# Stacks sent out side by side, a second expert layer in tiles, and a shorter three-part split, in a two-slot network kernel

**Profile.** One profiled execution on the slowest core, in us unless ns is written; L12 is line 12 of the kernel. 1 busy time (PEld: TensorE's weight loads), 2 busy tenths in 40 slices (PEclk: granted clock), 3 DMA queues, 4 the chain that ended last, 5 costly groups with the idle time before them and its releaser, 6 DMA issues.

```text
span 5474.8 us, 64106 instructions
## 1 busy us (share of the span) xinstructions
PE 4175.0 (76%) x23372; PEld 2124.6 (39%) x23372; DVE 3708.9 (68%) x8799; ACT 2574.6 (47%) x3557; POOL 950.7 (17%) x413
## 2 busy tenths in 40 slices
PE   4568787967887688689679579677978677888769
PEld 2224444424353245335226225424424334344316
DVE  6998866355878777734877887744487998653442
ACT  3334254555753353473454363153666542544364
POOL 2541000000522210000330240000044340000000
PEclk8788888978897799788889779777989897888689
DMA  3320212111312301201320320211122122110210
GB/s 141 99 73 29 43 23 44 23 24 38 92 32 66 74 23 34 54 2 26 84 63 5 93 75 1 46 31 34 23 67 66 62 66 39 23 31 15 44 24 5
DMA packets 138953, 251.62 MB, mean 46 GB/s; under 512 B 18320, under 2 KB 60304, under 8 KB 132112
## 3 DMA queue, kind: packets, MB, share of 16 engines
q1 hardware_dynamic: 138640, 247.53, 17.6%
HBM read 214.82 MB, written 32.64 MB: 45 GB/s over the span
## 4 chain that ended last, share of the span: by engine, by line
PE 46%; DVE 31%; ACT 10%; issue 6%; DMA 3%; POOL 3%; SPq 1%; DVEq 0%; POOLq 0%; ACTq 0%
PE bank L1875 7%; PE bank L1885 7%; ACT arena L1762 5%; PE bank L1711 5%; DVE arena L833 4%; PE bank L796 3%; PE bank L1685 3%; DVE arena L1626 3%; PE bank L1059 3%; PE bank L1069 3%; DVE bank L825 2%; POOL arena L842 2%; DVE arena L1588 2%; PE bank L1607 2%; ACT arena L1616 1%
## 5 line engine op out<-in xcount | busy, mean ns | idle before, releaser
L842 POOL TENSOR_TENSOR arena<-arena 128x1024 f32<-128x1024 f32 x256 | 761.9, 2978 | 985.6 <-DVE arena L833 938.4
L1762 ACT ACTIVATE arena<-bank 128x1024 f32<-128x1024 f32 (+3 forms) x768 | 693.7, 920 | 404.9 <-PE bank L1685 263.9
L796 PE MATMUL bank<-arena,consts 128*128 128x512 f32 x1024 | 583.1, 702 | 217.0 <-POOL arena L842 216.3
L531 POOL TENSOR_TENSOR small<-small,mhalf 128x4 f32<-128x4 f32 x120 | 130.6, 1089 | 3483.7 <-DVE small L514 3483.3
L833 DVE TENSOR_TENSOR_SCAN arena<-arena,bank 128x1024 f32<-128x1024 f32 x256 | 583.9, 2283 | 17.5 <-ACT arena L811 6.5
L1896 ACT ACTIVATE arena<-bank,weights 128x512 f32<-128x512 f32 x512 | 349.0, 688 | 405.0 <-PE bank L1875 395.7
L1875 PE MATMUL bank<-arena,weights 128*128 128x512 f32 x1024 | 504.6, 614 | 12.7 <-ACT arena L1896 12.5
L1885 PEld LDWEIGHTS bank<-weights,arena 128*128 128x128 f32 x4096 | 478.6, 193 | 64.6 <-issue 63.3
L811 ACT ACTIVATE arena<-arena,weights 128x511 f32<-128x511 f32 x512 | 339.0, 714 | 342.0 <-DVE arena L833 293.9
L1626 DVE CUSTOM_DVE_ANT_0 arena<-bank,arena 128x256 f32<-128x256 f32 x1024 | 374.1, 421 | 175.4 <-ACT arena L1616 174.8
L1885 PE MATMUL bank<-weights,arena 128*128 128x128 f32 x4096 | 483.1, 276 | 9.3 <-DVE arena L1909 9.1
(11 more groups left out here) (287 smaller groups left out, 6287.4 us busy)
## 6 DMA issues: line engine op xcount, KB each, us to landing
arena<-rows_dram SPq DMA_DIRECT2D x512, 256.0 KB, 3.3
parts<-arena SPq DMA_DIRECT2D x128, 192.0 KB, 4.1
arena<-parts SPq DMA_DIRECT2D x128, 192.0 KB
arena<-parts SPq DMA_DIRECT2D x128, 128.0 KB
arena<-in_tables SPq DMA_DIRECT2D x32, 256.0 KB, 2.9
arena<-parts SPq DMA_DIRECT2D x128, 64.0 KB
weights<-in_wts SPq DMA_DIRECT2D x1, 7644.0 KB, 27.7
diffs<-arena SPq DMA_DIRECT2D x32, 96.0 KB, 6.1
```

What stands on the lines that cost most here:

```text
L796: last = pe.matmul(bank(s, 2 + h)[:, :], I, BX(s, n)[:, h, :], start=n == 0, stop=n == NS - 1)
L842: g.tensor_tensor(BX(s, n), BX(s, n), CB(s, n).unsqueeze(1).to_broadcast([P, 2, T]), ALU.mult).then_inc(c.raises("state_c"), 1)
L1762: a.activation(quad_probs(s, kt, two, n), both_banks(s, 0, n), ACT.Exp, scale=SCORE_SCALE).then_inc(c.drains(1), 1)
```

**Timings so far.**

| | before |
|---|---|
| median time, 3 runs | 5476.81 us (5476.56 to 5487.6) |
| profiled execution, its own time | 5476.56 us |
| its span in the trace | 5474.8 us |
| TensorE matmul (PE) busy | 4175.0 us, 76% |
| VectorE (DVE) busy | 3708.9 us, 68% |
| ScalarE (ACT) busy | 2574.6 us, 47% |
| GpSimd (POOL) busy | 950.7 us, 17% |
| mean granted TensorE clock | 0.843 of full |

**Reference program.**

```python
x = x + mamba(norm(x))            # two directions
x = x + experts0(norm(x))
x = x + linear_attention(x)
x = x + experts0(norm(x))
x = x + retention(x)              # 16 heads of width 8
x = x + experts1(norm(x))         # full attention, then 8 experts of width 512
x = x + latent_attention(norm(x)) # causal
x = x + experts1(norm(x))
# in experts1, all eight experts are computed for every token:
for e in range(8):
    h = gelu(out1 * msk @ We1[e] + be1[e]); acc = acc + (h @ We2[e] + be2[e]) * gate
# retention and attention begin with
scores = einsum('bhqd,bhkd->bhqk', q, k)
```

**Patch.** The split into three parts writes its last part straight from the subtraction. The sync engine's stage sends out q's and k's parts before it waits for a landing, and sends the differences ahead of k's stack. The second expert layer is issued as tiles (0, 1), (2) and (3) after the first layer's matmuls 1, 2 and 3. The five TURNS strings are new; that of TensorE has 4725 entries for 4501, the others are as long as before.

```diff
-    "stack": {"ones": 1, "parts_out": 64, "stacked": 16 * 4 * len(RUNS)},
+    "stack": {"ones": 1, "q_out": 32, "k_out": 32, "stacked": 16 * 4 * len(RUNS)},
...
             c.link(v.tensor_copy(parts[1], rest))
-            c.link(v.tensor_tensor(rest, rest, parts[1], ALU.subtract))
-            return v.tensor_copy(parts[2], rest)
+            return v.tensor_tensor(parts[2], rest, parts[1], ALU.subtract)
...
+        def q_stack_y(c, s):
+            yield
+            nc.sync.wait_ge(c.sem("q_parts"), c.past("q_parts"))
+            parts_out(c, three(s, QP), parts_dram[s][0], "q_out")
+            yield
+            nc.sync.wait_ge(c.sem("k_parts"), c.past("k_parts"))
+            parts_out(c, three(s, KP), parts_dram[s][1], "k_out")
+            yield
+            nc.sync.wait_ge(c.sem("q_out"), c.nth("q_out", 32))
+            gather_stack(c, parts_dram[s][0], stacks(s, QS), False)
+
+        def k_stack_y(c, s):
+            yield
+            nc.sync.wait_ge(c.sem("k_out"), c.nth("k_out", 32))
+            yield
+            nc.sync.wait_ge(c.sem("ones"), c.nth("ones"))
+            gather_stack(c, parts_dram[s][1], stacks(s, KS), True)
+
+        def stack_y(c, s, arg):
+            yield from q_stack_y(c, s)
+            yield from k_stack_y(c, s)
+
+        def stack_diff_y(c, s, arg):
+            yield from q_stack_y(c, s)
+            yield
+            nc.sync.wait_ge(c.sem("diff_parts"), c.past("diff_parts"))
+            parts_out(c, diff_parts(s), diff_dram[s], "diff_out")
+            yield from k_stack_y(c, s)
+            yield
+            nc.sync.wait_ge(c.sem("diff_out"), c.nth("diff_out", 32))
+            gather_stack(c, diff_dram[s], stack_d(s), True)
...
-            a.wait_ge(c.sem("parts_out"), c.past("parts_out"))
+            a.wait_ge(c.sem("q_out"), c.past("q_out"))
+            a.wait_ge(c.sem("k_out"), c.past("k_out"))
...
                 pe.matmul(bank(s, j % 2)[:, :], w("We1", e * H1 + j * P, P), ar(s, OT1, T), start=True, stop=True).then_inc(c.fills(j % 2), 1)
-            if e:
-                yield from moe1_second(c, s, e - 1)
+                if e and j:
+                    yield
+                    if j == 1:
+                        pe.wait_ge(c.drained(1), c.fill_past(1))
+                        pe.wait_ge(c.drained(2), c.fill_before(2))
+                    last = moe1_tiles(s, e - 1, ((), (0, 1), (2,), (3,))[j])
+                    if j == 3:
+                        last.then_inc(c.fills(2), 1)
```

More of the change, by code:

```diff
@@ L150 @@
[L150 to L153, removed]
@@ new lines @@
+        "111011100111100011001101100011111111111000010111000001110010010000101100000101000111110000100100100001011111001111000000"
+        "011101000001000000000000001000001000010000000000000000000111100001000010101000001001000001111000001000001011010000101010"
+        "100000000000000111001111111111111111101100000001101110111111111110000000000000000100111000000000010000111000110011110000"
+        "001111111000001011011011010100111001010110010101100101011001010110010101100101010000100110110101001001000100000111011111"
@@ new lines @@
+        "111110010000000000000001111101110111101101011101101101101101010111111010100011010101111111111111100000110101001011010100"
+        "101011001001010110010101010110010100001110111000000000001111101011001101101101101100110110110011011011011011001001000001"
+        "101010111011011011111011011111111011001001100010000100011000010001000010001100101001010000001010000000011101000110011111"
+        "111111111111111111111111111111111111111111111",
+    "vector":
+        "101110011011111101100111111110011000100000001100100000000000010011000011001000000110010000001100100000011001100110000111"
+        "100011011111111001100111111111111011001100110000110011000001100110000001100110000000000001000010000100001000011100100000"
+        "000110001110011101011001011000000000000000000110001111000001111000000111100000000001100110000000000110011000000110000110"
+        "011011110000110110011000011110011011110110000000010010010000101110001100010010000110011000110110011100000010000100000000"
+        "000000111100001110111110111111011111111100000000001011111101111110011011111101111001001000100000011110001000110001111001"
+        "110010100000101101101111111111100011010011101100111100110011110011001111001100111100110011110011001111001100011111111111"
+        "111111111111011111111111111111110111110001100101110001111101100111111100111111110011111110011111111110000000000000000000"
+        "000001001000000000000001001100110010001010100001110001111111111111111111111111111110110111111111010011100110111010000000"
+        "111111111111100000000000000000000000000000010000111111011111101110001110011011110010111100000000000001100001101111110110"
+        "101101111100000000000000000000000000000001000000000000000000100000000000000000011100011010010011001000000110000110000000"
+        "011000000000000000011000000000000001100000000001100001100011010000010110100001001100000000001011110001111000001110000001"
+        "111000000111100000011110000001111000000111100000011111111111111001100110111101101111000011011000000111001011101000000001"
+        "000000000111100011110000011100000011110000001111000011000000110000001100110000001111111100001100110111100000000000000001"
+        "111111111110000110001100000011000110000001110101110010100100010110110111111111111100001100100111001100111100110011110011"
+        "001111001100111100110011110011001110011111111111111111111101111110111111111111111000111001111111110111111110111101111110"
+        "111111111111111111111011111111111110011100111111111111111111111100110011110011111110000000110110111111000011011001100110"
+        "011011011111111111100000000000000000000000000000000001101111110111000000010000000111100001100000011000000011000000110011"
+        "110010100100001111111111111111111111111111110111111111111111110000000110001111110111111001100001110011111100111111001100"
+        "001101111110110011011111000000000000000000000000000000000100000000000000001000000000000000010011000101000011101000000000"
+        "000000000000000010000001100000000000000110000000000000000001100000001100011000000000000011000001111000100000000000000100"
+        "010001000000010000001001100000000000101111011111111111000011011001100011011110011011110110111111111111111111111111111100"
+        "001110001000111010000011111000111111111110000011110000001111000000111100000011110000001111000000111100000011111111111100"
+        "001111011011011110000000100101010100110101111101101100110001000100011000110001100010011100111101111101100011110110111101"
+        "101111111111111111110011001001001001001000011001100100100100100110010000111111111111111111111111111111111111111111111111"
+        "111111111111111111111011101111111111111010011000111111101110111011111111111011100111111110000110011111111001111111001100"
+        "110110110110110111110000000000000000000000000000000000100000000000001111011101110000000000100001111000110000001100000001"
+        "100000001100111100110010000011111111111111111111111111111111110111111111111100000001000111111101111111001001100111110011"
+        "111001111100110000101111110110011011110000000000000000000000000000010000000000000000000010000000000000000001110001101000"
+        "101100100011000000110000000000011000000000000000011000000000000110000000011000000111110000101010100011010000000010010010"
+        "011001011100110100000111100000011110000001111000110001100000011110000001111000000111111110000111111110110110111100001101"
+        "100000011100101110100000000100100100110100111001101000001111000000111100000011110000001111111111111111111100000011111111"
+        "111111111111000000111000000110011011010101101111111100111111100000001110011111011111101111111111111110001110011111100111"
+        "000111000110001000100010001100111100101101110100011010011111111111110110011001000011010011101100111100110011110011001111"
+        "001100111100110011110001111111111111111111111111110111111111111110111111111111110001001011000111111100011111111110011111"
+        "110011111111001111111110000000000000000000000001001000000000000001001100110010010101000000001111111111111111111111111111"
+        "111110011111111111111111111111011011110111110000000000001000000000001000000000001001100011001000011111111111111111111111"
+        "11110111111111111011100000001001000001110011100110010000000111111111111111111",
@@ new lines @@
+    "scalar":
+        "000000000000000101011011110110101110101010010010011110000001001001001010100100000000001111110101111111011100000100010000"
+        "100000000001000000000010000000011010110100010000001000100000000000000000000000000001111111111111111110111100101111111111"
+        "110111011010110100101010011010011100111001100111001100111001100111001100111001100111000001000000010001000010011000000000"
+        "000000000001000000000000010100000000000000001101001011101101100110110110110001110110110011011011000100011111111111101111"
```

(95 more changed lines are left out.)

154 lines of the change are left out of this document (42 added, 112 removed).

**Effect.** Change in run time: -1.4%.

| | before | after |
|---|---|---|
| median time | 5481.85 us (5476.56 to 5487.6, 4 runs) | 5409.35 us (5390.92 to 5415.37, 4 runs) |
| ratio to before | 1 | 0.9862 (95%: 0.9834 to 0.989) |
| profiled execution, its own time | 5476.56 us | 5390.92 us |
| its span in the trace | 5474.8 us | 5389.1 us |
| TensorE (PE) matmul busy, and the rest of the span | 4175.0 us, 1299.8 us | 4186.9 us, 1202.2 us |

A forecast was written before the change was run, and what follows sets the result against it. The prediction took a handover between engines, not one engine, to hold the kernel. Split 15 us, stacks 20 us and expert-layer cut 5 to 10 us gave 40 to 45 us off 5476.8: 5435 us, 8 in 10 between 5375 and 5500.

The forecast's parts named there:

- The split: VectorE's 120 three-part splits: one 330 ns instruction less each, 40 us in all, a third to half on the path: 15 us.
- the chain's shares: Chain that ended last, where the change acts: TensorE holds 46%, VectorE 31%, read as a handover between engines.
- The stacks: DMA queue's landings of q, k and differences: about half of 228.7 and 83.2 us waits overlapped, 20 us of path.
- The cut of the second expert layer: TensorE's 112 blocks of 32 matmuls: cutting lets the other slot in 1 to 2 us earlier; 5 to 10 us gain.
- The new order being taken as about as good as the old: Order of work on the engines: assumed about as good as before, with no gain or loss in the sum.
- The prediction's way to the slower side: TensorE: 336 pieces each expose a 193 ns weight load, or order adds waits: 65 us more, 5540 us; slower overall 0.24.

**Why the prediction was right, and where not.**

**The outcome and its cause.** It was forecast that the kernel becomes faster by 40 to 45 us, to 5435 us; it became faster by 72.5 us, to 5409 us. The direction was right. The main cause is not one of the three edits but the order of work laid for them: with the same edits under the old order (111 of 112 expert layers cut) the kernel took 5503 us, ratio to before 1.0032, and with the new order 5409 us, ratio 0.9862. The order makes 93 us between the two (1.70% of 5482 us). Nor is it the order alone: under the code of before it took 5715 us. The whole gain comes only from the two together.

Put one after the other, in shares of the time before (5482 us): stacks under the old order -0.14%, 8 us; the split on top of them -0.43%, 24 us; the cut on top of both +0.89%, 49 us lost; the new order on top of all -1.70%, 93 us. By the means of the runs that is a gain of 76 us, by the medians 72.5 us. These shares belong to this sequence of steps: with the order first, the order costs 233 us and the edits bring 306 us.

That the time came out inside the range and on the right side is in part luck. Of the four steps, the two that measured most stood in the sum as a small gain (the cut, 5 to 10 us) and as nothing (the order); they measured 49 us of loss and 93 us of gain, and mostly cancel. The prediction also took the chain's shares (TensorE 46%, VectorE 31%) for the place where the change acts; they are shares of the whole span and don't say what holds the stages that it touches.

**The split** was put at 15 us of the path, from 40 us of VectorE. It measured 24 us under the old order, 0.43% of the time, with 10 to 37 us as its interval: the mechanism was right, and the 15 us are not contradicted.

**The stacks** were put at 20 us: about half of 312 us of waits for landings would be overlapped, and the other slot's work covers most of it anyway. Nearly all of the waits went (49 us are left), and yet with the stacks alone the kernel became faster by only 8 us. That the waits were covered was right, more so than assumed, and the rows point to the fixed order as the reason: with the stacks alone a slot sends its differences 6.0 us earlier in the first expert block, and its row maxima come 6.0 us later after them. Under the new order the landings do count: putting the landings back one at a time cost 174 us there, of which 99 us are seen in one wait: all 16 stages of row maxima then began with TensorE waiting for the differences (130.6 us, for 31.9 us).

**The cut of the second expert layer** was priced at 5 to 10 us of gain. This is the first step that failed: on top of the other two edits, under the old order, it costs 49 us (35 to 63 us). The waits that it was to fill in the other slot stayed (188.5 us for VectorE before the row maxima, 185.0 us with the block). Where the 49 us go is in part open. TensorE waited 14.7 us longer for VectorE to empty the bank that the early tiles fill (23.6 us for 8.9 us). Gelu waited 496.9 us for the first layer instead of 395.4 us, where tiles stand ahead of the matmuls that feed it; that this wait of ScalarE costs the kernel time is not shown. The prediction's way to the slower side, 336 smaller pieces that each expose a switch of weights, points to something that is there (loads of weights waited 159 us for their issue instead of 63 us), but no run gives its share, and the traced executions of the two kernels lie only 25 us apart.

**"The new order being taken as about as good as the old"** is the second step that failed, and the larger one. No term of the sum stood for it, and it holds the largest. With the same edits, TensorE's idle time falls from 1313.8 us under the old order to 1202.2 us under the new one, by 111.6 us, and two places make up most of it. Before the row maxima the idle time falls by 50.0 us: the wait for VectorE from 188.5 to 110.7 us, while a new wait of 31.9 us for the differences comes in. In the mamba block, which no edit touches, the wait for GpSimd falls by 48.6 us (224.8 to 176.2 us). In the stretch where the first can be seen best, a slot's row maxima start when their differences land, at 846 us, while the other slot is in its experts, and pieces of about 1 us of these stand between them; under the old order most of them ran after those experts had ended, with gaps of 1.5 to 3.3 us. The same order under the old code lowers both waits too (140.6 us for VectorE, 192.9 us for GpSimd), but there the row maxima wait 142.0 us for the differences, and the kernel is slow: the order pays with landings that come early enough for it. The rows show where TensorE stands less; how the 93 us divide among the stages is not shown, since no run moved one stage alone.

**What stays open.** Whether an order as well laid for the uncut layer would reach the same time. With the second layer put back as one block under the new order the kernel took 5534 us, but that order was laid for tiles; two orders laid anew, one for each form, took 5627 and 5615 us, both so far from the best that a difference of 13 us with overlapping intervals decides nothing.

**What to carry to other kernels.**

Where each engine's order over two streams is fixed in the program, an edit and the order are one change: a shorter transfer or a finer piece is worth what the order lets follow it, and it can cost under the order that was laid for the old pieces (here the second layer in tiles cost 49 us). Look, stage by stage, whether the time gained ahead of a fixed place is lost behind it again. And an experiment that puts one part back under the new order measures how badly that part fits (124 us for the second layer as one block and 174 us for the landings one at a time, against a whole gain of 72.5 us), not what it brought; the steps have to be built up from the old order as well.

**What the runs showed of the hardware.**

A load of ScalarE's tables took 1283 ns in every row. The new order has 281 of them for 204, and though ScalarE is busy for only 50% of the span, they were not free: in the chain that ended last the loads hold 143.2 us, for 65.8 us before. The Trainium skill, in "ScalarE: Activation LUTs", section "What ACT_TABLE_LOAD costs", gives the same 1283 ns and adds a drain of about 1380 ns per switch. This case's trace agrees with the first; of the second it shows nothing: the load begins 18 ns after the end of the instruction before it, as a median of the 280 loads that have a neighbour on both sides, and the next instruction starts 12 ns after it. The group of the Gelu of the experts in after, as an example:

```profile
L1918 ACT ACT_TABLE_LOAD x68 | 87.2, 1283 | 2.8 <-PE bank L1887 1.6
```

Five of the 120 subtractions of the split took 2.49 to 2.72 us in the trace of before, where 691 ns is the median. Each began 0.14 to 0.28 us after the start of one of GpSimd's operations of 2.35 to 2.45 us on 128x1024 floats, and ended 0.3 to 0.6 us after its end. With the stacks and the split changed under the old order there were again five, of 2.49 to 2.72 us; in after, where the order puts other work there, none took over 693 ns. In before, none of the other 115 ran at the same time as an operation of GpSimd. One such pair, from the order of time of GpSimd and of VectorE in the kernel with stacks and split under the old order (start us, us, engine, line):

```profile
2657.67 2.44 POOL L841 TENSOR_TENSOR arena<-arena 128x1024 f32<-128x1024 f32 x1 [1.39 <-DVE arena L832]
...
2657.95 2.72 DVE L610 TENSOR_TENSOR arena<-arena 128x512 bf16<-128x512 f32 x1
```

The Trainium skill, in "Trainium Architecture — The Big Picture", section "What this means for kernel authors", says that on the engines' side of SBUF only the port pair shared by VectorE and GpSimd contends, as an exclusive lock. These rows agree: the subtraction seems to stand until GpSimd has ended at 2660.11 us, and then takes 0.56 us.
